# Attention layers: the weights of layers 1 and 2 in twelve pieces, and another order on every engine

## The diff under test

The weights of layer 0 still come in one transfer. Those of layers 1 and 2 come in twelve transfers of 192 KB, one in a slot, alternating between two semaphores; each waits for the piece before it on the same semaphore, and GpSimd waits for its piece alone. The split of a part moves three slots earlier in the layer. In every slot the order of all queues is another one: the first `fetch` of a sample stands at the end of the slot of its own `lay`, the second `lay` at the head of the next slot, and the `store` ahead of the moves. The first V projection of a sample and its copy move into the slot before, and so does its third low half of Q and K. The low halves of contexts 1 and 2 (`low_ct`) and the third transpose move on into the next slot. The projections rotate through the three PSUM banks `pj` in another sequence (`BANK_ORDER`), and the waits for a free bank go with it. No arithmetic changes, and no bytes are added. Left out below are the new semaphores, `pieces()`, the wait of GpSimd in `split_weights`, and one line in each engine's crossing between the two kinds of layer.

```diff
@@ -256,8 +257,8 @@
         X, QK = (0, 1), (2, 3, 4)
         HI_STEPS = len(X) + len(QK)
-        CROSSING_BANKS = (dict(x0=0, x1=1, qk0=1, v0=0, qk1=1, v1=0, qk2=1), dict(x0=0, x1=1, qk0=0, qk1=1, qk2=0))
-        BANK_ORDER = ("v0", "x0", "v1", "back0", "x1", "back1", "qk0", "qk1", "qk2")
+        CROSSING_BANKS = (dict(x0=0, x1=1, qk0=1, v0=0, qk1=1, v1=0, qk2=1), dict(x0=0, x1=1, qk0=0, qk1=1, qk2=0, v0=1))
+        BANK_ORDER = ("x0", "v1", "x1", "back0", "back1", "qk0", "qk1", "qk2", "v0")
 
         def split_of(half, u, k):
 
...
@@ -352,11 +357,16 @@
                     sp.wait_ge(g_stored[u], 16 * (pair + 1) + START)
                 load(pair, u)
 
-            def load_weights(layer):
-
+            def load_part(new):
+
+                layer, part = layer_of(new[0]) + 1, 2 * (new[0] % HALVES) + new[1] - 4
+                if layer == LAYERS or not 0 <= part < PARTS:
+                    return
+                m, c = divmod(part, DC)
                 if layer >= 2:
-                    held(sp, back_made, at(NT, (layer - 1) * HALVES - 1, 1, NT), passed)
-                sp.dma_start(w_whole[layer % 2][:, :, :, :], att_w[bass.ds(layer, 1), :, :].rearrange("o p n -> p (o n)").rearrange("p (m c n) -> p m c n", m=4, c=DC)).then_inc(w_loaded, 16)
+                    sp.wait_ge(back_made, at(NT, (layer - 1) * HALVES - 1, 1, NT))
+                held(sp, w_part_loaded[part % 2], pieces(layer, part) - 16, passed)
+                sp.dma_start(w_whole[layer % 2][:, m, c, :], att_w[layer, :, (m * DC + c) * D:(m * DC + c + 1) * D]).then_inc(w_part_loaded[part % 2], 16)
 
             def move(half, u, c):
 
...
@@ -381,41 +391,41 @@
             def slot(new, cur, prev, old, stored):
                 if prev:
-                    fetch(*prev, 0)
-                    lay(*prev, 2)
-                if cur:
-                    move(*cur, 2)
-                if prev:
-                    fetch(*prev, 1)
+                    lay(*prev, 1)
                 if stored:
                     store(*stored)
                 elif prev == first:
                     g_store(*g_odd)
                 if cur:
+                    move(*cur, 2)
+                if prev:
+                    fetch(*prev, 1)
+                    lay(*prev, 2)
+                if cur:
+                    load_again(*cur)
+                if prev:
+                    fetch(*prev, 2)
+                if new:
+                    move(*new, 0)
+                if cur:
                     lay(*cur, 0)
-                if prev:
-                    fetch(*prev, 2)
-                if new:
-                    move(*new, 0)
-                if cur:
-                    load_again(*cur)
-                    lay(*cur, 1)
                 if new:
                     move(*new, 1)
-                if new and new[1] and new[0] % HALVES == 2 and layer_of(new[0]) + 1 < LAYERS:
-                    load_weights(layer_of(new[0]) + 1)
+                    load_part(new)
+                if cur:
+                    fetch(*cur, 0)
 
             def crossing():
                 for c in range(DC):
                     move(*first, c)
                 load_again(*first)
                 g_store(*g_even)
+                move(*second, 0)
                 lay(*first, 0)
-                move(*second, 0)
-                lay(*first, 1)
                 move(*second, 1)
-
-            start(sp, *g_stored, *stored, *moved, *laid, *fetched)
+                fetch(*first, 0)
+
+            start(sp, *g_stored, *stored, *moved, *laid, *fetched, *w_part_loaded)
             g_load(0, 0)
             sp.dma_start(ident[:, :], ident_dram).then_inc(g_ident_loaded, 16)
             for m in range(2):
...
@@ -574,19 +587,19 @@
                 if prev:
                     normalise(*prev, 2)
                 if cur:
+                    add_output_bias(*cur, layer_of(cur[0]))
                     normalise(*cur, 0)
-                if new:
-                    make_mask(*new, prev)
-                if cur:
-                    add_output_bias(*cur, layer_of(cur[0]))
-                    normalise(*cur, 1)
                 if old:
                     inverse_std(*old, EPS)
-                    layer_norm(*old)
-                if new:
-                    part = 2 * (new[0] % HALVES) + new[1] - 8
+                if cur:
+                    normalise(*cur, 1)
+                if new:
+                    part = 2 * (new[0] % HALVES) + new[1] - 5
                     if 0 <= part < PARTS and layer_of(new[0]) + 1 < LAYERS:
                         split_weights(layer_of(new[0]) + 1, part)
+                    make_mask(*new, prev)
+                if old:
+                    layer_norm(*old)
 
             def crossing():
                 g_share_of_x(*g_odd)
...
@@ -790,35 +803,36 @@
             def slot(new, cur, prev, old):
                 if old:
                     high_ct(*old, 2, layer_of(old[0]))
+                if new:
+                    high_xt(*new, 0)
                 if cur:
                     own_rows(*cur, 1)
                 if new:
-                    high_xt(*new, 0)
-                if cur:
-                    copy_v(*cur, 0)
+                    high_xt(*new, 1)
+                if cur:
+                    copy_v(*cur, 1)
                     exp(*cur, 0)
-                    copy_v(*cur, 1)
                     exp(*cur, 1)
-                if new:
-                    high_xt(*new, 1)
+                    own_rows(*cur, 2)
+                if new:
+                    high_qk(*new, 0, layer_of(new[0]))
                 if cur:
                     exp(*cur, 2)
-                    own_rows(*cur, 2)
                     exp(*cur, 3)
                 if new:
-                    high_qk(*new, 0, layer_of(new[0]))
                     high_qk(*new, 1, layer_of(new[0]))
                     own_rows(*new, 0)
                 if cur:
                     exp(*cur, 4)
+                    exp(*cur, 5)
                 if prev:
                     high_ct(*prev, 0, layer_of(prev[0]))
-                if cur:
-                    exp(*cur, 5)
+                if new:
+                    high_qk(*new, 2, layer_of(new[0]))
                 if prev:
                     high_ct(*prev, 1, layer_of(prev[0]))
                 if new:
-                    high_qk(*new, 2, layer_of(new[0]))
+                    copy_v(*new, 0)
 
             def crossing():
                 g_relu(*g_odd, 0)
...
@@ -1074,39 +1089,40 @@
                 dve.bn_aggr(mv[:, t, :], stats[:, t, :]).then_inc(aggr, 1)
 
             def slot(new, cur, prev, old):
-                if cur:
-                    mask_and_max(*cur, 0)
-                    low_qk(*cur, 2, layer_of(cur[0]))
+                if old:
+                    low_ct(*old, 1, layer_of(old[0]))
+                if prev:
+                    invert(*prev, 2)
                 if old:
                     low_ct(*old, 2, layer_of(old[0]))
+                if new:
+                    low_xt(*new, 0)
+                if cur:
+                    mask_and_max(*cur, 0)
+                    mask_and_max(*cur, 1)
+                if new:
+                    low_xt(*new, 1)
                 if prev:
                     turn(*prev, 2)
-                if cur:
-                    mask_and_max(*cur, 1)
-                if new:
-                    low_xt(*new, 0)
-                if cur:
-                    mask_and_max(*cur, 2)
+                if old:
+                    add_back(*old, 0)
+                if cur:
                     invert(*cur, 0)
                 if old:
-                    add_back(*old, 0)
-                if new:
-                    low_xt(*new, 1)
-                if old:
+                    statistics(*old, 0)
                     add_back(*old, 1)
                 if cur:
-                    mask_and_max(*cur, 3)
-                    turn(*cur, 0)
-                    invert(*cur, 1)
-                if old:
-                    statistics(*old, 0)
-                if new:
-                    low_qk(*new, 0, layer_of(new[0]))
-                if cur:
-                    mask_and_max(*cur, 4)
+                    mask_and_max(*cur, 2)
                 if old:
                     statistics(*old, 1)
                 if cur:
+                    mask_and_max(*cur, 3)
+                if new:
+                    low_qk(*new, 0, layer_of(new[0]))
+                if cur:
+                    mask_and_max(*cur, 4)
+                    invert(*cur, 1)
+                    turn(*cur, 0)
                     mask_and_max(*cur, 5)
                 if new:
                     low_qk(*new, 1, layer_of(new[0]))
...
@@ -1114,10 +1130,8 @@
                     turn(*cur, 1)
                 if prev:
                     low_ct(*prev, 0, layer_of(prev[0]))
-                if cur:
-                    invert(*cur, 2)
-                if prev:
-                    low_ct(*prev, 1, layer_of(prev[0]))
```

(124 more changed lines are left out.)

## The computation

```python
def _L1_gnn_ref(seq_inputs, Wq, bq, Wk, bk, Wv, bv, Wf, bf, graph_mask):
    q = _heads(seq_inputs @ Wq + bq)
    k = _heads(seq_inputs @ Wk + bk)
    v = _heads(seq_inputs @ Wv + bv)
    scores = jnp.einsum('bhqd,bhkd->bhqk', q, k) / np.sqrt(HEAD_SIZE)
    bias = jnp.where(graph_mask, 0.0, NEG)[:, None]
    probs = jax.nn.softmax(scores + bias, axis=-1)
    ctx = jnp.einsum('bhqk,bhkd->bhqd', probs, v)
    ctx = ctx.transpose(0, 2, 1, 3).reshape(seq_inputs.shape[0], seq_inputs.shape[1], H)
    return ctx @ Wf + bf
...
x = _layernorm(x + _L0_gnn_ref(x, adj, ...), axis=-1)
x = _layernorm(x + _L1_gnn_ref(x, ..., adj), axis=-1)
x = _layernorm(x + _L2_gnn_ref(x, ..., adj), axis=-1)
x = _layernorm(x + _L3_gnn_ref(x, ..., adj), axis=-1)
```

## Baseline

| | before |
|---|---|
| median of 3 runs | 2781.39 us (2778.41 to 2787.47) |
| the profiled execution: its own time | 2783.93 us |
| the profiled execution: span | 2782.1 us |
| TensorE busy | 2652.4 us (95%) |
| VectorE busy | 2426.9 us (87%) |
| ScalarE busy | 2387.9 us (86%) |
| GpSimd busy | 1806.7 us (65%) |
| DMA read and written | 219.24 MB, 201.33 MB |
| mean granted TensorE clock | 0.991 |

### Profiler output for the unedited kernel

The page is one execution under the profiler, slowest core; times in us unless marked ns, Lnnn a source line. Parts: engine busy times, 40 slices in busy tenths (PEclk is TensorE's granted clock), DMA queues, the critical chain, the costliest instruction groups (busy, mean ns, idle before and its releaser), DMA issues. The chain is left out here.

```text
span 2782.1 us, 66657 instructions
## 1 busy us (share of the span) xinstructions
PE 2652.4 (95%) x20128; PEld 2398.0 (86%) x20128; DVE 2426.9 (87%) x7209; ACT 2387.9 (86%) x6600; POOL 1806.7 (65%) x1550
## 2 busy tenths in 40 slices
PE   7999999999998899999999999999999999999996
PEld 7888888888887898889899888888898898989995
DVE  6899989998987888889899888888898998988996
ACT  7999999999997788778888778888888888888884
POOL 3777776667666567675666666766665666666665
PEclk9999999999999999999999999999999999999998
DMA  3111110111015777777788877777887888787885
GB/s 97 32 33 39 38 38 27 38 39 38 26 46 177 245 243 239 234 241 244 244 250 249 267 234 233 238 233 244 249 250 239 246 249 244 243 245 245 253 249 179
DMA packets 383586, 500.42 MB, mean 180 GB/s; under 512 B 58112, under 2 KB 345728, under 8 KB 382848
## 3 DMA queue, kind: packets, MB, share of 16 engines
q1 hardware_dynamic: 383232, 496.16, 57.8%
HBM read 219.24 MB, written 201.33 MB: 151 GB/s over the span
## 5 line engine op out<-in xcount | busy, mean ns | idle before, releaser
L560 POOL TENSOR_TENSOR probs<-probs,recs 128x1024 f32<-128x1024 f32 x288 | 545.8, 1895 | 537.5 <-DVE recs L1049 537.4
L781 ACT ACTIVATE probs<-logits,nmax 128x256 f32<-128x256 f32 x1152 | 576.2, 502 | 87.3 <-DVE nmax L1036 79.8
L1057 DVE STREAM_TRANSPOSE turned_sb<-probs 128x512 f32<-128x512 f32 x576 | 611.6, 1101 | 29.7 <-POOL probs L560 29.6
L1036 DVE CUSTOM_DVE_ANT_0 logits<-s,mask 128x256 f32<-128x256 f32 x1152 | 441.4, 418 | 157.2 <-PE s L1442 134.8
L76 PE MATMUL pj<-xt_hi,w_lo 128*128 128x256 f32 x1728 | 486.5, 282 | 0.7 <-issue 0.7
L774 ACT ACTIVATE stack<-split 64x768 fp32r<-64x768 f32 x576 | 484.3, 841 | 3.4
L77 PE MATMUL pj<-xt_lo,w_hi 128*128 128x256 f32 x1728 | 481.8, 279 | 0.0
L78 PE MATMUL pj<-xt_hi,w_hi 128*128 128x256 f32 x1728 | 481.8, 279 | 0.0
L766 ACT ACTIVATE split<-pj,bc 128x256 fp32r<-128x256 f32 x576 | 239.9, 468 | 197.1 <-PE pj L78 157.4
L652 ACT ACTIVATE g_exps<-g_v,g_nmax 128x256 f32<-128x256 f32 x768 | 385.1, 514 | 2.9 <-DVE g_nmax L946 0.7
L1441 PE MATMUL s<-stack 128*128 128x256 f32 x1152 | 318.0, 298 | 22.4 <-DMA stack<-split 19.2
(11 more groups left out here) (118 smaller groups left out, 7388.1 us busy)
## 6 DMA issues: line engine op xcount, KB each, us to landing
turned<-turned_sb SPq DMA_DIRECT2D x288, 512.0 KB, 2.9
pt_copy<-turned SPq DMA_DIRECT2D x288, 512.0 KB, 4.9
stack<-split SPq DMA_DIRECT2D x576, 128.0 KB, 3.2
y<-out SPq DMA_DIRECT2D x128, 384.0 KB, 5.2
x<-y SPq DMA_DIRECT2D x96, 384.0 KB, 4.3
x<-x SPq DMA_DIRECT2D x32, 384.0 KB, 3.1
adj<-adj SPq DMA_DIRECT2D x128, 64.0 KB, 4.1
w_whole<-att_w SPq DMA_DIRECT2D x3, 2304.0 KB, 11.0
```

The lines of the kernel that those rows point to most:

```text
L560: pool.tensor_tensor(probs[:, heads, :, :].rearrange("p h t n -> p (h t) n"), probs[:, heads, :, :].rearrange("p h t n -> p (h t) n"), rec ...
L781: last = act.activation(probs[:, (HEADS * u + h) % 4, t, :], logits[:, h % 2, t, :], ACT.Exp, scale=-1.0, bias=nmax[:, u, h, t:t + 1], acc ...
L1036: last = dve.tensor_tensor_reduce(out=logits[:, h % 2, t, :], in0=s_ps[h % 2][:, t, :], in1=mask[u][:, t, :], scale=-HEAD_DIM ** -0.5, sca ...
L1057: last = dve.transpose(turned_sb[b][:, :, :].rearrange("p k (z h q) -> p k z h q", z=NT, h=2 * NT)[:, :, kt], probs[:, 2 * b:2 * b + 2, :, ...
```

## Measured

Run time went down by 2.5%.

The changed kernel takes 2709.89 us (median of 4 runs, 2703.95 to 2711.2) against 2779.9 us for the kernel before: ratio 0.9746, 95% interval 0.9725 to 0.9768, so about 70 us less. The span of the profiled execution fell from 2782.1 to 2707.5 us.

A forecast was written before the change was run, and what follows sets the result against it. TensorE, busy 483.18 of 500 us in a steady stretch of the attention layers, was taken as the bound. 2781 less 9 for the weight loads and 13 for the new orders gave 2759 us, range 2732 to 2788 us.

The forecast's parts named there:

- The prediction said faster: Whole kernel: faster by over 0.3% given 0.69, within 0.3% 0.14, slower by over 0.3% 0.17.
- The term of the weight load: Slots around the two one-piece 2304 KB loads: each costs 4.7 us, so about 9 us should come back with twelve pieces.
- the sum's term for the new orders: All queues reordered in every slot: a fifth of the 66 us of TensorE idle time freed, estimated at 13 us.
- 66 us of idle time: TensorE over some 96 slots: 16.8 us idle per 500, the most a better order frees unless busy matmuls hold pauses.
- The slot of 20.33 us: One sample's share of the attention layers' work, taken from ten output stores between 1676.45 and 1879.76 us.
- The strongest way to a slower kernel: VectorE's new order delays masked maxima or low halves by 0.35 us a slot: costs 34 us, less 9, giving 2806 us.

## Looking back

### Why the prediction was wrong

The main cause of the measured gain, ratio 0.9746 or some 70 us, is the order of the DMA queue. The attention layers run as slots, one sample's share of the work each. In a slot a transfer (`lay`) writes a pair of transposed probabilities to DRAM, and another (`fetch`) reads it back for TensorE's context matmuls. The fetch of a sample's third pair stood behind a `lay` that waits for VectorE's transpose of the next sample, so it landed late, and TensorE idled ahead of the contexts. With only these two statements exchanged in the kernel before, the time fell by 44 us (ratio 0.9843). Next comes the weight split, which held back GpSimd's normalisation and so VectorE's third transpose in 24 slots: moved alone, it gave 24 us (0.9912). The weights in pieces alone gave 8 us (0.9972). The three together gave 87 us (0.9687), and all the new orders alone, with the load in one piece, 61 us (0.9781). How the 61 us divide among the orders of the changed kernel is not measured; the 44 and the 24 us are those of the old orders.

Point by point:

- The prediction said faster, with TensorE as the engine that bounds, and both were right: TensorE's idle time fell from 129.7 us (span less busy time) to 66.6.
- The term of the weight load, 9 us for two loads, came out near: 8 us measured (3 to 13 by the interval), and 9.2 us of busy time back in the two stretches. Its working was off, and the closeness is in part luck: it took the four slots around a load against four of 20.33 us, but only one of the four holds a weight split. Against that one and three plain slots of 19.55 us a load costs 7.0 us, or 14 for two.
- The step that failed is the sum's term for the new orders: a fifth of the idle time, 13 us, an estimate with no row behind it. It measured 61 us. No fraction had to be guessed: in the profile of before the contexts' weight loads waited 56.6 us in all, 53 times, and in one slot the fetch leaves 0.46 us behind a `lay` that waits for another engine.
- I didn't follow that wait because its largest part names VectorE's `ct_lo` as the releaser. That name was wrong: the code waits there only for low halves of the sample before, done some 17 us earlier in the same slot, and with the fetch alone moved the entry vanished, while VectorE's order was untouched.
- The prediction took 66 us of idle time, extrapolated from one stretch, as the most that a better order can free, unless busy matmuls hold pauses. They do: with the early fetch, the moved split and the pieces put into the old orders, the time fell by 87 us, of which the pieces alone give 8. A slot fell by 1.3 to 1.4 us where weights are split, while TensorE's idle time before was only 16.8 us in a stretch of 500, or 0.68 us a slot, and 3788 matmuls fit into 500 us that are 100% busy where 3624 were 97% busy. The Trainium skill, "Trainium Kernel Development and Optimization", section "Performance Expectations", says that matmul busy time is a bad metric of the distance to the limit, since matmuls are pipelined, and names the weight loads' busy share as a good one. The traces agree: that share rose from 445.75 to 465.96 us of 500, by 4.5%, with the matmuls' count (4.5%), and the matmuls' busy time by 3.5%.
- The slot of 20.33 us that the prediction called steady was no plain slot: all ten had a weight split in them. Plain slots took 19.55 us. That difference, in the trace before the change, points at the second cause; the run with the split alone moved shows it.
- The strongest way to a slower kernel, VectorE's new order delaying maxima or low halves that TensorE waits for, did not come: the waits of TensorE's weight loads that end at VectorE total 14.0 us in the changed kernel, and 17.7 us in the kernel before without those that name `ct_lo`.

What stays open: the changed kernel is some 16 us slower than the kernel before with those three edits (0.9746 against 0.9687; slots of 19.1 to 19.2 us against 19.0). Its trace has a wait of about 0.25 us ahead of the first contexts in 95 slots (23.7 us in all), against 0.2 us in one slot with the three edits, and 28 waits ahead of the later contexts (18.9 us) against 5 (8.3 us). That is where the difference may lie, but no run isolated it.

### What to carry to other kernels

In an in-order queue, look for an entry whose data is ready and that stands behind an entry waiting for another engine: exchanging two statements was worth 44 us of 2782. A short job of an engine that is 65% busy can still hold the loop, if it stands ahead of what a busier engine waits for; put it where the queue idles. Before a slot's time is called steady, compare it with slots that lack the occasional job, and when a wait ends at an engine that had long been done, look at the DMA that the same instruction needs.

### What the runs showed of the hardware

The fetch of 512 KB has a median time to landing of 4.9 us in the kernel before, but in the slot where TensorE idled 1.29 us for it the late fetch took 6.7 us, and TensorE started 6.8 us after its issue. In the changed kernel with the fetch put back behind the `lay`, the median was 5.0 us, and in one slot the fetch took 5.6 us, with TensorE starting 5.7 us after its issue. So the median was no safe room for this transfer; what delayed these two was not isolated.

A pause of some 3 us in every slot came with a lower clock of TensorE. In that run the mean granted clock was 0.93 in a stretch of 500 us, and 1.00 in the same stretch of the changed kernel; TensorE's busy time over the whole run rose by 150 us for the same 20128 matmuls. In one slot TensorE paused 3.33 us until 1923.1 us; the granted clock was 1.00 before the pause, 0.50 from 1924.5 to 1927 us, which is the lower of its two levels (1.2 instead of 2.4 GHz), and 1.00 again from 1927.5 us. Behind the one-piece load of before the mean was 0.92 over 20 us in which TensorE idled for 5.
